# Relative position terms: three pairs of heads in one matmul, and products copied to SBUF before they are split

### Which function is being tuned?

```python
def _get_rel_pos(rel_pos, q_size, k_size):
    coords = jnp.arange(q_size)[:, None] - jnp.arange(k_size)[None, :] + (k_size - 1)
    return rel_pos[coords]
...
# rel_h[query, y] = q[query] . rel_pos_h[row of query - y + 47]
# rel_w[query, x] = q[query] . rel_pos_w[column of query - x + 47]
```

### What was edited?

One matmul now streams the queries of three pairs of heads at one position, 144 columns, and writes 144 of 256 floats in PSUM, so that eight positions fill four banks. ScalarE copies such a block of 1,152 elements per partition whole to a buffer `terms` in SBUF, from where it and VectorE make the parts as before, in units of 384 elements. The order is now: all columns of a batch entry's three tiles, then all rows. All queries are loaded at the start, one load per batch entry. The stores of columns are issued when all three tiles are done (54), those of rows after each half of the blocks, each for half of the positions (2 x 36).

```diff
@@ -1852,67 +1852,91 @@
-    N = B * NH3 // HEADS
+    NP = NH3 // HEADS
+    ROWS = 8
+    NBLK = H // ROWS
+    GROUPS = [(b, s) for b in range(B) for s in (1, 0)]
+    HALVES = 2
+    N = len(GROUPS) * NBLK * NP
     with Phase(nc, "re") as ph:
         rel = ph.sb("rel", [128, 2, 2 * H - 1, HEADS])
-        qs = ph.sb("qs", [128, 2, L])
-        p = [[ph.sb(f"p{a}{r}", [HEADS * H, 2, L], BF16) for a in range(3)] for r in range(2)]
-        rest = ph.sb("rest", [HEADS * H, 2, 8, H])
-        ps = [ph.psum(f"ps{r}", [HEADS * H, 8, H]) for r in range(2)]
-        s_rel, s_mm, s_p0, s_rest, s_p1, s_p2 = (ph.sem(n) for n in "rel matmul part0 rest part1 part2".split())
-        s_q = [ph.sem(f"q{r}") for r in range(2)]
+        qs = ph.sb("qs", [128, B, NP, L])
+        p = [[ph.sb(f"p{a}{r}", [HEADS * H, NP, L], BF16) for a in range(3)] for r in range(2)]
+        rest = ph.sb("rest", [HEADS * H, 2, ROWS, H])
+        ps = ph.psum("ps", [HEADS * H, 2, ROWS, 256])
+        terms = ph.sb("terms", [HEADS * H, 2, ROWS, NP * H])
+        s_rel, s_mm, s_terms, s_p0, s_rest, s_p1, s_p2 = (ph.sem(n) for n in "rel matmul terms part0 rest part1 part2".split())
+        s_q = [ph.sem(f"q{b}") for b in range(B)]
         s_out = [ph.sem(f"out{r}") for r in range(2)]
-        NC = 12
-        STORES = 3 * HEADS * (NBX + 2)
+        W_STORES, H_STORES = 3 * HEADS * NP * NBX, 3 * HEADS * NP * 2 * HALVES
 
         def by_column(ap):
 
             return ap.rearrange("p (r b y x) -> p b x r y", b=NBX, y=BY, x=BX)
...
+        def unit(n):
+
+            g = n % NP
+            blk = n // NP % NBLK
+            group = n // NP // NBLK
+            return group, GROUPS[group][1], blk, g
+
+        def at(a, n):
+
+            group, s, blk, g = unit(n)
+            ap = p[group % 2][a][:, g, :]
+            if s == 0:
+                return rows_first(ap[:, blk * BROW:(blk + 1) * BROW])
+            return by_column(ap)[:, blk // 2, ROWS * (blk % 2):ROWS * (blk % 2) + ROWS]
+
+        def of(ap, n):
+
+            return ap.rearrange("p k (r y) -> p k r y", y=BY) if unit(n)[1] else \
+                ap.rearrange("p k (b x) -> p k b x", b=NBX)
+
+        def terms_of(n):
+
+            group, s, blk, g = unit(n)
+            return of(terms[:, n // NP % 2, :, g * H:(g + 1) * H], n)
 
         with nc.Block() as block:
...
             @block.sync
             def _(sp):
                 sp.dma_start(rel[:, :, :, :], relw).then_inc(s_rel, 16)
-                q_v = q.rearrange("(h p) n -> h p n", p=128)
-                for r in range(2):
-                    sp.dma_start(qs[:, r, :], q_v[r]).then_inc(s_q[r], 16)
-                for h in range(N):
-                    r = h % 2
-                    if h + 2 < N:
-
-                        sp.wait_ge(s_mm, NC * (h + 1))
-                        sp.dma_start(qs[:, r, :], q_v[h + 2]).then_inc(s_q[r], 16)
-                    for s in range(2):
-
-                        sp.wait_ge(s_p2, NC * h + NC // 2 * (s + 1))
-                        for a in range(3):
-                            for g in range(HEADS):
-                                head = HEADS * h + g
-                                rows = p[r][a][g::HEADS, s, :]
-                                if s == 0:
-                                    n = HALF * BY
-                                    for half in range(2):
-                                        sp.dma_start(rel_h[head, half, n * a:n * (a + 1), :],
-                                                     rows[n * half:n * (half + 1), :]).then_inc(s_out[r], 16)
-                                else:
+                q_v = q.rearrange("(b g p) n -> b p g n", b=B, p=128)
+                for b in range(B):
+                    sp.dma_start(qs[:, b, :, :], q_v[b]).then_inc(s_q[b], 16)
+                for group, (b, s) in enumerate(GROUPS):
+                    r = group % 2
+                    base = NBLK * NP * group
+                    if s == 1:
+
+                        sp.wait_ge(s_p2, base + NBLK * NP)
+                        for g in range(NP):
+                            for e in range(HEADS):
+                                head = NH3 * b + HEADS * g + e
+                                for a in range(3):
+                                    rows = p[r][a][e::HEADS, g, :]
                                     for bx in range(NBX):
                                         sp.dma_start(rel_w[head, bx, BX * a:BX * (a + 1), :],
                                                      rows[BX * bx:BX * (bx + 1), :]).then_inc(s_out[r], 16)
-                for r in range(2):
-                    sp.wait_ge(s_out[r], 16 * STORES * (N // 2))
+                        continue
+                    for i in range(HALVES):
+
+                        sp.wait_ge(s_p2, base + NBLK * NP * (i + 1) // HALVES)
+                        part = slice(i * L // HALVES, (i + 1) * L // HALVES)
+                        n = HALF * BY
+                        for g in range(NP):
+                            for e in range(HEADS):
+                                head = NH3 * b + HEADS * g + e
+                                for a in range(3):
+                                    rows = p[r][a][e::HEADS, g, part]
+                                    for half in range(2):
+                                        sp.dma_start(rel_h[head, half, n * a:n * (a + 1), part],
+                                                     rows[n * half:n * (half + 1), :]).then_inc(s_out[r], 16)
+                sp.wait_ge(s_out[0], 16 * B * W_STORES)
+                sp.wait_ge(s_out[1], 16 * B * H_STORES)
 
             @block.tensor
             def _(pe):
@@ -1922,63 +1946,75 @@
 
                     return rel[:, s, H - 1 - pos:2 * H - 1 - pos, :].rearrange("p c g -> p (c g)")
 
-                for h in range(N):
-                    r = h % 2
-                    pe.wait_ge(s_q[r], 16 * (h // 2) + 16)
-                    for m in range(NC):
-                        s, n = m // (NC // 2), NC * h + m
-                        if n >= 2:
-
-                            pe.wait_ge(s_rest, n - 1)
-                        for k in range(8):
-                            pos = 8 * (m % (NC // 2)) + k
-                            at_q = rows_first(qs[:, r, m * BROW:(m + 1) * BROW])[:, k] if s == 0 else \
-                                by_column(qs[:, r, :])[:, pos // BX, pos % BX]
-                            last = pe.matmul(of(ps[m % 2][:, :, :], m)[:, k], table(s, pos), at_q,
+                for group, (b, s) in enumerate(GROUPS):
+                    if s == 1:
+                        pe.wait_ge(s_q[b], 16)
+                    for blk in range(NBLK):
+                        i = NBLK * group + blk
+                        if i >= 2:
+
+                            pe.wait_ge(s_terms, i - 1)
+                        for k in range(ROWS):
+                            pos = ROWS * blk + k
+                            if s == 0:
+                                at_q = qs[:, b, :, blk * BROW:(blk + 1) * BROW]\
+                                    .rearrange("p g (b y x) -> p y g b x", b=NBX, y=BY)[:, k]
+                            else:
+                                at_q = qs[:, b, :, :].rearrange("p g (r b y x) -> p b x g r y", b=NBX, y=BY, x=BX)[:, pos // BX, pos % BX]
+                            last = pe.matmul(ps[:, i % 2, k, 0:NP * H], table(s, pos), at_q,
                                              start=True, stop=True, skip_group_check=True)
                         last.then_inc(s_mm, 1)
...
             @block.scalar
             def _(act):
-                for h in range(N):
-                    r = h % 2
-                    if h >= 2:
-
-                        act.wait_ge(s_out[r], 16 * STORES * (h // 2))
-                    for m in range(NC):
-                        act.wait_ge(s_mm, NC * h + m + 1)
-                        act.activation(at(r, 0, m), of(ps[m % 2][:, :, :], m), ACT.Copy).then_inc(s_p0, 1)
+                def evict(i):
+                    act.wait_ge(s_mm, i + 1)
+                    if i >= 2:
+
+                        act.wait_ge(s_rest, NP * (i - 1))
+                    act.activation(terms[:, i % 2, :, :], ps[:, i % 2, :, 0:NP * H], ACT.Copy).then_inc(s_terms, 1)
+
+                def high(n):
+                    group, s, blk, g = unit(n)
+                    if n % (NP * NBLK) == 0 and group >= 2:
+
+                        act.wait_ge(s_out[group % 2], 16 * (H_STORES if group % 2 else W_STORES) * (group // 2))
+                    act.wait_ge(s_terms, n // NP + 1)
+                    act.activation(at(0, n), terms_of(n), ACT.Copy).then_inc(s_p0, 1)
+
+                evict(0)
+                for i in range(N // NP):
+                    high(NP * i)
+                    if i + 1 < N // NP:
+                        evict(i + 1)
+                    for g in range(1, NP):
+                        high(NP * i + g)
 
             @block.vector
```

(24 more changed lines are left out.)

### What does the profiler show before the change?

How to read it: one execution, slowest core, us unless ns; L and a number is a source line. 1 busy time by engine, 2 the same in 40 slices (tenths; PEclk the granted TensorE clock), 3 DMA queues, 4 the chain that set the end, 5 groups by cost and what they waited for, 6 DMA issues and landing times. The chain is left out here.

```text
span 9443.6 us, 125480 instructions
## 1 busy us (share of the span) xinstructions
PE 7616.2 (81%) x39156; PEld 3431.1 (36%) x39156; DVE 6880.8 (73%) x13906; ACT 4379.4 (46%) x8904; POOL 1600.1 (17%) x1412
## 2 busy tenths in 40 slices
PE   4955777776766699999999999953487899999994
PEld 2522333333434133333333333321257344444442
DVE  3858999997344488888888888839643566666662
ACT  0264333333222588888888888811023232322330
POOL 0004777774221000000000000004034000000000
PEclk9968999999886599999999999976785899999996
DMA  4146666664253211011111111041353534444425
GB/s 164 46 163 198 193 195 193 195 192 152 89 236 83 69 31 26 22 30 31 31 31 31 31 31 31 4 185 45 136 206 92 99 77 92 78 81 81 84 44 184
DMA packets 427110, 939.83 MB, mean 100 GB/s; under 512 B 139933, under 2 KB 263829, under 8 KB 397656
## 3 DMA queue, kind: packets, MB, share of 16 engines
q1 hardware_dynamic: 421368, 925.86, 33.8%
q10 hardware_dynamic: 5184, 7.08, 0.2%
HBM read 680.00 MB, written 252.72 MB: 99 GB/s over the span
## 5 line engine op out<-in xcount | busy, mean ns | idle before, releaser
L2360 DVE TENSOR_REDUCE at_nmax<-at_ps 128x1 f32<-128x464 f32 (+1 forms) x2160 | 1372.2, 635 | 318.0 <-PE at_ps L2184 307.3
L2289 ACT ACTIVATE at_junk<-at_ps,at_nmax 128x464 bf16<-128x464 f32 (+1 forms) x2160 | 1393.4, 645 | 376.6 <-DVE at_nmax L2360 347.8
L2334 DVE SCALAR_TENSOR_TENSOR at_w<-at_ps,at_e 128x464 f32<-128x464 f32 (+1 forms) x2160 | 1354.2, 629 | 22.1 <-PE at_ps L2184 21.6
L2285 ACT ACTIVATE at_e<-at_ps 128x464 f32<-128x464 f32 (+1 forms) x2160 | 1180.1, 546 | 119.6 <-PE at_ps L2184 116.6
L2718 ACT ACTIVATE at_w<-at_ps 128x768 f32<-128x768 f32 x648 | 525.0, 810 | 1344.3 <-PE at_ps L2647 1344.2
L799 POOL TENSOR_TENSOR ss_read<-ss_state,ss_cb 128x768 f32<-128x768 f32 x576 | 1041.8, 1809 | 147.7 <-DVE ss_state L926 110.0
L2755 DVE TENSOR_REDUCE at_nmax<-at_ps 128x1 f32<-128x384 f32 x1296 | 682.0, 554 | 400.6 <-PE at_ps L2621 342.1
L871 ACT ACTIVATE ss_ps<-ss_dt,ss_a_rate 128x768 f32<-128x768 f32 x576 | 521.3, 905 | 917.5 <-DVE ss_state L926 911.9
L2184 PE MATMUL at_ps<-at_ka,at_qa 96*128 96x464 bf16 (+1 forms) x2160 | 808.2, 374 | 107.9 <-ACT at_junk L2289 57.5
L834 PE MATMUL ss_ps<-ss_read,ss_idn 128*128 128x512 f32 (+1 forms) x2304 | 840.1, 489 | 34.3 <-POOL ss_read L799 34.3
L926 DVE TENSOR_TENSOR_SCAN ss_state<-ss_ps,ss_carry,ss_drive 128x768 f32<-128x768 f32 x384 | 838.7, 2186 | 0.0
(11 more groups left out here) (214 smaller groups left out, 11236.1 us busy)
## 6 DMA issues: line engine op xcount, KB each, us to landing
ss_cb<-c_rows SPq DMA_DIRECT2D x1152, 192.0 KB, 3.4
split<-ps_p SPq DMA_DIRECT2D x72, 576.0 KB, 6.1
gn_x<-x SPq DMA_DIRECT2D x12, 2304.0 KB, 16.2
plain<-ps_y SPq DMA_DIRECT2D x24, 1152.0 KB, 4.2
at_rel<-rel_h SPq DMA_DIRECT2D x108, 216.0 KB
xn<-gn_x SPq DMA_DIRECT2D x9, 2304.0 KB, 9.6
at_xs<-split SPq DMA_DIRECT2D x36, 576.0 KB
at_xs<-split SPq DMA_DIRECT2D x36, 432.0 KB
```

The source lines that it names most:

```text
L2285: act.activation(e[:, (NC * (tb + k) + c) % EB, 0:chunks[c][1]], bank(SCORE_B, tb + k, c), ACT.Exp).then_inc(s_keys_exped, 1)
L2289: act.activation(junk[:, (NC * (ta + k) + c) % NA, 0:chunks[c][1]], bank(SCORE_A, ta + k, c), ACT.Exp, bias=nmax[:, ta + k, c:c + 1], accu ...
L2334: dve.scalar_tensor_tensor(w[:, t % WB, part(c)], bank(GATE, t, c), 1.0, e[:, (NC * t + c) % EB, 0:chunks[c][1]], ALU.mult, ALU.mult, accu ...
L2360: dve.tensor_reduce(nmax[:, ta + k, c:c + 1], bank(SCORE_A, ta + k, c), AX.X, ALU.max, negate=True).then_inc(s_max_taken, 1)
```

### How fast was the old version?

| what | value |
|---|---|
| median of three | 9440.01 us |
| profiled execution, its own time | 9445.49 us |
| its span | 9443.6 us |
| the phase: first load issued, next phase's first issue | 7059.6 us, 7313.0 us |
| first matmul of the phase, last work of GpSimd in it | 7065.6 us, 7299.2 us |
| one load of queries (1152 KB), issue to landing | 5.5 to 6.6 us |
| ScalarE's first part, 96x384, shortest / median / longest | 486 / 1139 / 1895 ns |
| stores of the phase | 72 of 108 KB (rel_h), 108 of 72 KB (rel_w) |
| granted TensorE clock in the phase | 0.50 |

### What happened to the run time?

New time over old: 1.0041, so close to no change.

The changed kernel takes 9475.71 us (median of six, 9467.86 to 9478.42) against 9433.86 us of six runs of the kernel before on the same chip (9432.41 to 9443.45). The medians lie 42 us apart. The ratio is 1.0041, with a 95% interval of 1.0028 to 1.0054: slower by 39 us, 26 to 51 us by the interval. The profiled executions differ less, by 30.8 us (spans of 9474.4 and 9443.6 us).

What follows compares the result with a forecast made beforehand. SyncE's store issues were taken to bound the phase's end: row units save 22 us, start costs about 5 us twice, but 54 and 72 issues outlast the arithmetic, ending the phase 27 us later. Forecast 9466 us, range 9440 to 9482 us.

Steps and rivals of the forecast that it cites:

- The chain of causes: In the one changed phase: row units save 22 us, but store issues outlast the arithmetic; phase ends 27 us later.
- Issues cost by number, not by bytes: SyncE's stores: constant cost per issue whatever the bytes; 72 half-wide ones cost 53 us per batch entry instead of 27.
- The queue of issues behind the last column group: SyncE at the phase's end: 54 rel_w issues (34.6 us) and 72 rel_h issues (53.6 us) follow from about 7249.5 us.
- the ring of VectorE and GpSimd: Mutual waiting that paces units, unchanged by the change: 3.80 us per column unit, 1.91 us per row unit.
- The saving in the arithmetic: TensorE loads a third of the weights; 36 row units save about 0.6 us each, 22 us.
- The columns: The 36 column units, held by split, cast and subtraction at 3.80 us in all, save nothing.
- The other side: Half-wide stores issue in half the time, column units reach 3.4 us: 9430 us; faster by over 0.2% was given 0.09.

### Why was the prediction right, and where its terms were off?

**The main cause.** The change makes the kernel slower, 9475.71 against 9433.86 us, because 72 small stores stand behind the last arithmetic, and one queue issues them one after another at 0.75 us each. In that tail of 53.8 us no engine computed and the DMA engines were busy for 20% of the time. With the row stores issued full-wide, 36 for the same bytes, the kernel took 9448.34 us; with half of the last 72 issued from ScalarE's idle queue it took 9447.98 us. Each takes 27 us off the phase, by a different way, and each leaves the kernel's time not clearly apart from that of the one before (9441.88 us beside them), though the phase is still 8 us longer in the profiles. With the same stores in the old order of the work, behind which column units follow, the doubled number cost nothing (9437.47 against 9438.2 us). And with the changed kernel's rows put before its columns, so that only 54 issues stand at the end, the phase was 21.9 us shorter and the kernel took 9452.97 us.

**How near it came.** The forecast was 9466 us, 26 us more than before, in a range of 9440 to 9482 us. The phase was to grow by 27 us and grew by 34.6 us in the profile, in which the queue of last stores began 8 us later than forecast. The chain of causes was the right one; one term was missing.

**Issues cost by number, not by bytes: right.** The prediction took the steady pace of the old stores as a price for each issue and expected 53.6 us for 72 half-wide ones. They took 53.78 us. The steady pace was a hint and no proof; the proof is that 36 stores of twice the size took 26.75 us.

**The queue of issues behind the last column group: right.** It was to start at 7249.5 us and end the phase near 7340 us; it started at 7255.15 us, and the next phase began at 7345.27 us, though in this execution everything ahead ran 2.4 us earlier, so that it was 8 us late. From the queue's start to the next phase that is 90.1 us, where about 90.5 us were forecast. The medians differ by 42 us, and the 34.6 us of the phase are within the interval of the difference (26 to 51 us).

**The term that was missing: a wait for buffers.** The prediction counted 35 us for the first row group and 68 us for the second column group. The column group took 68.0 us, but the row group 39.6 us. ScalarE waited 7.6 us at the start of the second column group until the column stores of the first, 54 issues of 34.1 us, had landed, since the third group writes where the first had written; that held up the last row unit, and the ring of VectorE and GpSimd, in which each waits for the other's use of the two buffers of `rest`, stood for 4.7 us. The issues delay not only the end but also the middle. This is 4.7 of the 8 us by which the queue was late; the first column group was 2.6 us longer than the 76 us counted for it, and the first matmul came about 1 us later.

**The saving in the arithmetic: the size was right, and the cause given is enough but not the only one.** The prediction gave the row units 22 us less, because TensorE would load a third of the weights and fall below the ring of VectorE and GpSimd. Before, 36 row units took about 91 us (15.1 us for six). Of the changed kernel's, 17 took 33.0 us and the other 18, in the last group, 33.5 us, so that 36 take about 68 us, 22 us less. TensorE did fall below the ring: most blocks of row units took it 4.1 to 4.2 us, against 5.75 us for three units, and it waited before each. When the order was turned round, so that a row group came first and nothing was buffered ahead of it, its units also ran at 1.92 us from the first on; narrow matmuls were not tried in that order. But with three matmuls of 48 columns in place of each wide one, so with all the weight loads back and 7.8 us a block, the row units behind a column group ran at 1.92 us too. What carries them there is most likely depth: the kernel before let TensorE be two units ahead, the changed one lets it be four blocks of three units ahead, and the column units (3.8 us each) leave it the time to get there. No run added buffers alone. In this order of the work the wide matmul is worth 8.7 us of the phase (one run), 7.6 us of them at its start, where nothing is buffered yet.

**Where the 22 us went.** The first group starts with empty buffers: GpSimd's first work came 12.8 us after the first matmul, where it was 6.8 us, since a block of three units is multiplied and copied whole, and ScalarE copies the second block before it makes the second unit's first part. The wait for buffers added 4.7 us. With 2 to 3 us less that were not taken apart, the arithmetic as a whole is 14.0 us shorter. The load of three times the queries takes 5.7 us of that back (predicted 5), and the tail takes 42.9 us.

**The columns: right.** Split, cast and subtraction form one ring that two buffers of `rest` close; with the source in SBUF in place of PSUM 18 units took 68.0 us, 3.78 us each, against 3.80 us before.

**The other side did not come.** The way to a faster kernel that the prediction named, 9430 us, needed half-wide stores issued in half the time and column units of 3.4 us. No run shows either: an issue took 0.75 us for 54 KB and 0.74 us for 108 KB, and a column unit 3.78 us.

### What carries over to other kernels?

Count the DMA issues of each queue and give each the price that the trace shows; then ask which of them come after the last arithmetic. Splitting a store so that its first half can leave early can pay only if the queue is idle by then: here it was still busy with the stores of the group before, and the split doubled the tail. If a tail of issues can't be avoided, order the work so that the group with the fewest issues comes last (21.9 us here), or share them between two queues (26.7 us). And before a busy engine is made faster, ask whether more buffers alone would let it run ahead through the stretch in which it is the slowest; the run with narrow matmuls suggests it here, and no run tried it by itself.

### What did the runs show of the hardware?

Rows of the same trace show what a store costs to issue: 0.63 us for one of 16 rows and 72 KB, 0.74 us for 24 rows and 108 KB, 0.75 us for 24 rows and 54 KB. Half the bytes left the price where it was. The store of fewer rows was the cheaper one; whether the rows are the reason was not tried. Loads were cheaper: the two loads of queries, 3.5 MB each, took 0.95 us together to issue.

A matmul shows as two passes in these traces, 16 for the eight matmuls of a block. At a granted clock of 0.50, the level of 1.2 GHz, 16 passes of 144 columns took 4.15 to 4.20 us, 0.26 us each, against 0.16 us for a pass of 48 columns: three times the columns for 1.6 times the time. With the rows put before the columns, two blocks took 2.20 us each at a granted clock of 1.00, the level of 2.4 GHz, and later ones 4.20 us at 0.50.

The granted clock was 0.50 over the whole phase before, in which TensorE was busy for 33.9 of 40 us between 7180 and 7220 us. In the changed kernel, whose TensorE was busy for 7.92 of 20 us between 7200 and 7220 us, the mean was 0.61 there, between the two levels. What made it rise was not tried, and it moved nothing in these stretches, since TensorE waits there for the others.
